# The tail of a fused attention and mixture-of-experts block: the last expert's sum and the last layernorm's mean on TensorE, the squares on ScalarE

### What does this kernel compute?

```python
def _L0_ffn_ref(x, ...):            # x: 32 x 64 x 128, f32
    ...                             # layernorm, attention, h = layernorm(out)
    gate = softmax(h @ gate_w + gate_b)
    hid = gelu(einsum('bsd,edf->bsef', h, w1) + b1)
    exp_out = einsum('bsef,efd->bsed', hid, w2) + b2
    moe = einsum('bse,bsed->bsd', gate, exp_out)          # 8 experts
    return layernorm(moe, ln_g, ln_b)

x = x + tanh(g_xattn[0]) * _L0_xattn_ref(_layernorm(x), ctx, ...)
x = x + tanh(g_ffn[0]) * _L0_ffn_ref(_layernorm(x), ...)
```

### What was edited?

The sums and turns of the last group's tiles become two products per tile that accumulate in the same bank: `y_T` and the last expert's `e_out`, each as the stationary operand against a moving `center`, which is the identity less 1/128 everywhere. The result is the turned sum with its mean already subtracted. ScalarE squares each bank and sums along the features in the same instruction (`accum_out`), and takes the logarithm with the factor 1/128 and eps, then the exponential. VectorE keeps the last expert's bias and gate, multiplies the centred bank by `tg_g`, and finishes as before. `center` is made by VectorE between the first group's experts and the loop over the others.

```diff
+        y_ss = sb("y_ss", [P, PER])
+        center = sb("center", [P, D])
...
+        y_sq = over("y_sq", [P, PER, D])
...
             act.preload_act_table_set("natural_log_exp_and_others")
-            act.wait_ge(y_mvs, GROUPS * PER)
-            act.activation(y_v[:, :], y_mv[:, :, 1], ACT.Ln, bias=eps2[:, 0:1]).then_inc(y_vs, 1)
+            for c in range(PER):
+                act.wait_ge(last_T, c + 1)
+                act.activation(y_sq[:, c, :], last_bank(c), ACT.Square, accum_out=y_ss[:, c:c + 1]).then_inc(last_squared, 1)
+            act.wait_ge(last_squared, PER)
+            act.wait_ge(y_rs, GROUPS - 1)
+            act.activation(y_v[:, :], y_ss[:, :], ACT.Ln, scale=1.0 / D, bias=eps2[:, 0:1]).then_inc(y_vs, 1)
             act.wait_ge(y_vs, GROUPS)
             act.activation(y_r[:, :], y_v[:, :], ACT.Exp, scale=-0.5).then_inc(y_rs, 1)
...
             experts(0, True)
+            dve.tensor_scalar(center[:, :], ident, -1.0 / D, None, ALU.add).then_inc(center_made, 1)
             with dve.Fori(1, GROUPS) as g:
                 experts(g, False)
             last = GROUPS - 1
             accumulate(last, E - 2, False)
             dve.wait_ge(gate_row_in[E - 1], 16 * GROUPS)
             dve.wait_ge(hid_used, GROUPS * NK)
-            dve.wait_ge(yT_ps, last)
-            dve.wait_ge(acc_done, last * (E - 1) + E - 2)
             for c in range(PER):
                 part = slice(c * P, (c + 1) * P)
                 dve.scalar_tensor_tensor(e_out[:, 1, part], ps_q[:, 1, part], cols[:, ROW_B2 + E - 1:ROW_B2 + E],
                                          gate_rows[:, E - 1, part], ALU.add, ALU.mult).then_inc(last_out, 1)
-                dve.wait_ge(last_out, c + 1)
-                dve.tensor_tensor(y_S[:, part], y_T[:, part], e_out[:, 1, part], ALU.add).then_inc(last_sum, 1)
             for c in range(PER):
-                dve.wait_ge(last_T, c + 1)
-                statistics(last, c, last_bank(c))
-            for c in range(PER):
-                scale(last, c, last_bank(c))
+                dve.wait_ge(last_squared, c + 1)
+                dve.tensor_tensor(y_g[:, c, :], last_bank(c), tg_g[:, :], ALU.mult).then_inc(y_norm, 1)
             for c in range(PER):
                 finish(last, c)
...
             for k in range(LAG):
                 second(GROUPS - 1, NK + k - LAG, False)
+            pe.wait_ge(center_made, 1)
+            pe.wait_ge(acc_done, (GROUPS - 1) * (E - 1) + E - 2)
+            pe.wait_ge(hid_done, GROUPS * NK)
+            pe.wait_ge(y_norm, (GROUPS - 1) * PER)
             for c in range(PER):
-                pe.wait_ge(last_sum, c + 1)
-                pe.transpose(last_bank(c), y_S[:, c * P:(c + 1) * P], ident).then_inc(last_T, 1)
+                part = slice(c * P, (c + 1) * P)
+                pe.matmul(last_bank(c), y_T[:, part], center[:, :], start=True, stop=False)
+                pe.wait_ge(last_out, c + 1)
+                pe.matmul(last_bank(c), e_out[:, 1, part], center[:, :], start=False, stop=True).then_inc(last_T, 1)
```

More of the change, by code:

```diff
@@ L233, in gated_block @@
         y_vs, y_rs = sem("y_vs"), sem("y_rs")
-        last_out, last_sum, last_T = sem("last_out"), sem("last_sum"), sem("last_T")
+        last_out, center_made, last_T, last_squared = sem("last_out"), sem("center_made"), sem("last_T"), sem("last_squared")
         y_norm, x1_biased, out_ready, stored = sem("y_norm"), sem("x1_biased"), sem("out_ready"), sem("stored")
```

### What did one profiled run look like?

The page is one execution under the profiler, slowest core; times in us unless marked ns, Lnnn a source line. Parts: engine busy times, 40 slices in busy tenths (PEclk is TensorE's granted clock), DMA queues, the critical chain, the costliest instruction groups (busy, mean ns, idle before and its releaser), DMA issues.

```text
span 512.0 us, 12518 instructions
## 1 busy us (share of the span) xinstructions
PE 453.3 (89%) x4795; PEld 369.8 (72%) x4795; DVE 413.8 (81%) x722; ACT 366.0 (71%) x650; POOL 272.4 (53%) x273
## 2 busy tenths in 40 slices
PE   3357879999999999999997776899999999999993
PEld 2245657788887888878876665688888888888882
DVE  0727888898889888898888764788889989988996
ACT  2626798888887888888876555567676776767672
POOL 4687789789989999899987644520000000000000
PEclk9868999999999999999999998999999999999997
DMA  4593000000000000000000000130300500410030
GB/s 94 187 293 85 2 17 17 18 3 17 19 17 15 5 17 18 3 3 3 3 1 3 2 4 0 40 127 1 104 2 0 186 0 0 121 64 0 0 82 21
DMA packets 24615, 20.37 MB, mean 40 GB/s; under 512 B 6923, under 2 KB 19014, under 8 KB 24566
## 3 DMA queue, kind: packets, MB, share of 16 engines
q1 hardware_dynamic: 24150, 19.48, 12.7%
q0 software_dynamic: 128, 0.20, 0.3%
q10 hardware_dynamic: 288, 0.00, 0.0%
HBM read 18.56 MB, written 1.11 MB: 38 GB/s over the span
## 4 chain that ended last, share of the span: by engine, by line
PE 52%; POOL 14%; DVE 14%; ACT 13%; issue 3%; SPq 2%; DMA 0%; DVEq 0%; POOLq 0%; ACTq 0%
PE ps_q L982 7%; PE ps_q L984 7%; PE ps_q L983 7%; POOL b_sh L457 5%; PE ps_t L1032 5%; PE ps_y L1118 5%; DVE b_mx L782 4%; DVE b_sh L779 3%; DVE a_ss L774 3%; PE ps_t L983 3%; PE ps_t L984 3%; PE ps_s L983 3%; PE ps_s L984 3%; PE ps_t L982 3%; PE ps_s L982 3%
## 5 line engine op out<-in xcount | busy, mean ns | idle before, releaser
L733 DVE TENSOR_TENSOR hid_lo<-hid,hid_hi 128x512 fp32r<-128x512 f32 x128 | 87.9, 691 | 17.6 <-ACT hid_hi L536 15.2
L509 POOL TENSOR_TENSOR y_v<-y_mv,eps 128x4 f32<-128x4 f32 x3 | 0.6, 199 | 128.7 <-DVE y_mv L901 128.7
L545 ACT ACTIVATE hid<-ps_s,cols 128x512 f32<-128x512 f32 x62 | 42.7, 689 | 23.4 <-PE ps_s L984 21.1
L545 ACT ACTIVATE hid<-ps_t,cols 128x512 f32<-128x512 f32 x62 | 42.6, 688 | 20.5 <-PE ps_t L984 20.5
L982 PE MATMUL ps_q<-hid_hi,w_hi 128*128 128x512 f32 x128 | 50.8, 397 | 0.1
L983 PE MATMUL ps_q<-hid_lo,w_hi 128*128 128x512 f32 x128 | 50.7, 396 | 0.0
L984 PE MATMUL ps_q<-hid_hi,w_lo 128*128 128x512 f32 x128 | 50.4, 394 | 0.0
L457 POOL TENSOR_TENSOR b_sh<-b_sh,b_mx 128x1024 f32<-128x1024 f32 x16 | 30.5, 1904 | 26.3 <-DVE b_mx L782 26.3
L536 ACT CAST hid_hi<-hid 128x512 fp32r<-128x512 f32 x64 | 39.8, 621 | 6.0 <-ACT hid L545 0.7
L1118 PE MATMUL ps_y<-wo_s,b_aT 128*128 128x128 f32 x256 | 33.3, 285 | 6.8 <-ACT b_aT L683 6.1
L1118 PEld LDWEIGHTS ps_y<-wo_s,b_aT 128*128 128x128 f32 x256 | 31.2, 199 | 8.7 <-issue 7.5
(11 more groups left out here) (206 smaller groups left out, 1404.4 us busy)
## 6 DMA issues: line engine op xcount, KB each, us to landing
gate_rows<-gates_dram SPq DMA_DIRECT2D x32, 256.0 KB, 4.9
w_whole<-in_L_ffn_w_dram SPq DMA_DIRECT2D x8, 512.0 KB, 7.7
x_in<-in_x_dram SPq DMA_DIRECT2D x16, 64.0 KB, 1.8
c_in<-in_ctx_dram SPq DMA_DIRECT2D x16, 64.0 KB, 2.0
m_in<-in_mask_BxSxS_if_dram SPq DMA_DIRECT2D x32, 32.0 KB, 2.1
out_dram<-y_all SPq DMA_DIRECT2D x3, 256.0 KB, 2.5
wqkv_whole<-in_L_ffn_Wq_dram SPq DMA_DIRECT2D x1, 512.0 KB, 3.9
wqkv_whole<-in_L_ffn_Wk_dram SPq DMA_DIRECT2D x1, 512.0 KB, 4.5
```

What stands on the lines that cost most here:

```text
L545: act.activation(hid[:, k % RING, :], hid_bank(g, k), ACT.Gelu_apprx_tanh, bias=cols[:, ROW_B1 + k:ROW_B1 + k + 1]).then_inc(hid_done, 1)
L733: dve.tensor_tensor(hid_lo[:, k % RING, :], hid[:, k % RING, :], hid_hi[:, k % RING, :].bitcast(F32), ALU.subtract).then_inc(lo_done, 1)
```

### How long did it take before?

| what | value |
|---|---|
| time, median of 3 runs | 514.86 us (514.08 to 515.24) |
| time of the profiled execution | 513.85 us |
| its span in the profile | 512.0 us |
| TensorE matmul busy | 453.3 us (89%) |
| VectorE busy | 413.8 us (81%) |
| ScalarE busy | 366.0 us (71%) |
| GpSimd busy | 272.4 us (53%) |
| TensorE's granted clock, mean over the span | 0.974 of full speed |
| TensorE's granted clock, 502.8 to 506.2 us | 0.94 |
| TensorE's granted clock, 506.2 to 512.0 us | 0.50 |

### Did it help?

Run time stayed within half a per cent, down by 0.44%.

Over 22 runs of each on the same chips the kernel before took 514.81 us (median) and the changed kernel 513.05. The ratio, with its 95% interval, is 0.9956 [0.9940, 0.9972]: 2.3 us faster, between 1.4 and 3.1. The medians lie only 1.8 us apart; the means, 515.33 and 513.19 us, lie 2.1 apart, as six runs of the kernel before took more than 516 us and none of the changed kernel did. The runs of the changed kernel spread from 511.54 to 515.10 us. In eight traces of this study the time at which the first expert's output is weighed lies anywhere between 339.1 and 343.1 us, in kernels with and without the change, so that part of the spread arises long before the tail. Differences of 1 us are therefore read from the traces, between two events that both lie after that point.

What follows compares the result with a forecast made beforehand. ScalarE's squarings were to bound the tail, bringing the first finishing product from 508.33 to about 506.9 us; with 0.05 us for the centred identity, 514.86 less 1.38 gave 513.5 us, range 512.7 to 514.4.

Steps and rivals of the forecast that it cites:

- the price of the squarings: ScalarE's squaring with its sum in the tail, put at 0.5 to 0.6 us each, as no row showed one.
- the term for everything outside the tail: Outside the last group's end, only the making of the centred identity was counted, at 0.05 us.
- the forecast 1.38: The predicted net gain in us, taken from 514.86; the first finishing product was put 1.4 us earlier.
- VectorE's chain sets the end, and the stores follow: In the tail, waits are almost all VectorE's; stores and span end move with the first finishing product, then at 508.33 us.
- The outputs no longer wait for the sums: VectorE's four last-expert outputs, freed from one another's sums, at most 0.36 us each, end by about 504.7 us.
- The outputs start when they did: VectorE's last-expert outputs start at 503.26 us in the kernel before; the forecast named no earlier start.
- The last pair of products ends near 505.2: TensorE's two products per tile, 0.275 us each, the first of each pair ready before, end near 505.2 us.
- ScalarE then becomes the bound, with 0.5 to 0.6 us for each squaring: In the tail, ScalarE's four squarings from about 504.0 us end at 506.0 to 506.4 and set the pace.
- Logarithm and exponential take 0.31 and 0.21 us: ScalarE's two steps after the squarings bring the first finishing product to between 506.6 and 507.0 us, say 506.9.
- The centred identity costs nearly nothing: One short VectorE instruction at the loop's start, where TensorE sets the pace, counted as 0.05 us.
- The way to the other side, a falling clock in the tail: TensorE's clock falls, eight products take 0.55 us each, first finish 508.9, total 515.4 us; chance of slower 0.05.
- The change acts only at the end of the last group: The change was to act only after TensorE has finished the expert products, in the last group's tail.

### Why was the prediction right about the direction and short in size?

The prediction was 513.5 us, a gain of 1.4, with a range of 512.7 to 514.4. The median of 22 runs, 513.05, lies in it, but against the kernel before on the same chips the ratio is 0.9956, which on 514.86 us is 512.6: the gain was 2.3 us, more than the range allowed for. The main cause is the tail. From the start of the last running sum to the first finishing product it fell from 5.81 to 3.89 us, and it is the same 3.89 when all old tiles are put back in their old places. A second cause, which the prediction did not have, is the place of the tiles: it shortens the expert loop by 0.77 us. Two steps failed, the price of the squarings and the term for everything outside the tail. The range allowed a gain of up to 2.2 us; a tail of 1.92 alone, or the forecast 1.38 with the loop's 0.77, would have stayed inside it, and both together, 2.69 by the traces, did not.

- **VectorE's chain sets the end, and the stores follow.** Right. The first finishing product starts at 506.13 instead of 508.25 us, the span ends at 509.9 instead of 512.0, and the time between them stayed at 3.8 us.
- **The outputs no longer wait for the sums.** Right, and this is the larger half of the tail's gain. With TensorE adding the last expert but mean and variance left on VectorE the tail took 4.32 us, so 1.49 of the 1.92 were there already, about 0.2 of it from the earlier start told in the next point; with VectorE's sums kept and only the squares moved to ScalarE it took 4.87. The prediction took the two together and did not say which mattered.
- **The outputs start when they did.** Missed by 0.21 us. The first output came 0.82 us after the start of the running sum in the kernel before, and 0.82 to 0.83 in the three other kernels that keep two waits ahead of the outputs (for the turn of the group before and for VectorE's own running sum); it came 0.61 after it in the changed kernel and the three others without these waits. Only TensorE waits for the running sum now. Where TensorE only adds, the outputs lie on the chain and the 0.21 us reach the end. In the changed kernel this is not shown: in its chain TensorE's first product of the running sum, at 503.03, stands in this place.
- **The last pair of products ends near 505.2.** Right in the number, 505.09, but partly by luck. The prediction let VectorE's outputs run until 504.7 and hold up the last products. The outputs ended at 503.97, and TensorE's own eight products, in a row from 503.03, set the end. A product was priced at 0.275 us, which is the row of one instruction; each of these products is two, and back to back the products start 0.22 apart. The Trainium skill's page "TensorE: Matmul & The Clock Gate", section "Step-by-step: what each phase is for", says that the next weights are loaded while a product runs; the trace agrees, with loads of 0.19 us that begin before the product ahead has ended.
- **ScalarE then becomes the bound, with 0.5 to 0.6 us for each squaring.** This step failed, in the bound and in the price. The four squarings were to take 2.0 to 2.4 us in a row and end at 506.0 to 506.4; from the first start at 503.77 to the end of the last sum at 505.47 they took 1.70. A squaring with its sum is an instruction of 0.28 us and a read of 0.19 that overlap, and in the kernel that leaves out the product of the running sum they start every 0.25 us. TensorE's pairs of products set the pace of 0.45, and leaving out one of each pair took a further 0.49 us off the tail. The price lay above a pass of 0.458 us that takes scale and bias from a column, while the squaring takes neither; the copy of 0.273 was the row to go by. The Trainium skill's page "ScalarE: Activation LUTs", section "What ACT_TABLE_LOAD costs", prices an activation with immediate scale and bias at 186 ns plus 0.833 ns for each element of a partition, and each scale or bias taken from a column at about 93 ns more. For 128 elements that is an estimate of 293 ns without and 479 with both from columns, and the traces agree to about 0.02 us, with 0.28 and 0.458 us.
- **Logarithm and exponential take 0.31 and 0.21 us.** Right: 0.30 and 0.21 us.
- **The centred identity costs nearly nothing.** Right. It took 0.216 us on VectorE, and the expert in which it is made (weighing to weighing) took 5.45 us against 5.46.
- **The way to the other side, a falling clock in the tail.** It did not happen. The granted clock stayed at 1.00 to 506.2 us; in the kernel before it was 0.94 from 502.8 to 506.2. The fall there cost nothing: the last turn took 0.45 us in that kernel and 0.33 in the one with the old tail and the new tiles, and both tails took 5.81.
- **The change acts only at the end of the last group.** This step failed too: all that lies outside the tail was put at nothing but 0.05 us for the centred identity, and the loop gave back 0.77. The new tiles, 132 f32 for each partition, push the tiles of the stages and of the loop to other addresses. The loop took 162.57 us with the old places (kernel before, and the changed kernel with its old tiles put back) and 161.79 to 161.82 with the new ones (five kernels, each with another tail, and the kernel before with nothing but an unused tile of that size). The granted clock was 1.00 from 345 to 500 us in all eight, so it is not the clock.

### What carries over to other kernels?

In a tail made of short dependent instructions, look first for pairs on one engine that alternate through a semaphore; giving the second half to an engine that can accumulate, here TensorE with an identity as the moving operand, was worth 1.49 us before any statistics were moved, some 0.2 of it from waits that this made needless. Price an instruction by the row whose operands are like its own, not by the row of the same size, and work out the pace of each engine in a pipeline of three before naming the one that binds. When a change adds a tile, run the kernel before with an unused tile of the same size: part of a small gain can come from the addresses alone.

### What did the runs show of the hardware that was not expected?

Laying 132 unused f32 for each partition in front of the tiles of the stages and of the loop, with no instruction changed, made 162.57 us of expert loop 0.78 us shorter. In the changed kernel, putting the old tiles back in their places made it as long as before to the hundredth. The profile has TensorE busy without a gap in this loop (155.00 of 155.00 us from 345 to 500 us, in all eight traces), so its products follow each other a little faster. Over 153 us of the loop they start on average 231.7 ns apart (steps of 200 to 260 ns, without the turns) in the two traces with the old places and 230.5 to 230.6 in the six with the new ones. One step changes most, that from the second to the third of a hidden block's three products: 232.5 to 232.6 ns with the old places and 225.4 to 225.7 with the new ones, which over its 109 occurrences is about 0.8 us. The other steps change by up to 4 ns in both directions. The tiles that these two products read lie ahead of the added ones and did not move. Which tile's address matters, and by what mechanism, no run here tells; it stays open.

The read of an activation's sum is an instruction of its own, of 0.19 to 0.22 us, but four squarings with their reads still started 0.25 us apart.
